# Expert layers of a transformer kernel: a region of rows per expert across parts of 8, 8 and 16 tiles

**Profiler page.** How to read it: one execution, slowest core, us unless ns; L and a number is a source line. 1 busy time by engine, 2 the same in 40 slices (tenths; PEclk the granted TensorE clock), 3 DMA queues, 4 the chain that set the end, 5 groups by cost and what they waited for, 6 DMA issues and landing times. The chain is left out here.

```text
span 3763.7 us, 77407 instructions
## 1 busy us (share of the span) xinstructions
PE 2870.1 (76%) x20969; PEld 2101.9 (56%) x20969; DVE 2418.0 (64%) x8183; ACT 2045.7 (54%) x4794; POOL 1098.7 (29%) x1397
## 2 busy tenths in 40 slices
PE   5888888554757658888897588829788888887784
PEld 3555555332446536666665478725555555566684
DVE  5888888846364448888878522243588788788422
ACT  4666666402411148888886244413688787753121
POOL 2222222002044321111110550341544454510614
PEclk8667767555869958778775699969687777768897
DMA  6000000000037500000000487716333333354564
GB/s 247 1 0 0 0 0 0 1 0 1 0 98 201 163 27 2 1 1 0 0 1 1 147 227 200 212 35 281 94 88 89 95 89 90 94 102 87 172 181 130
DMA packets 368862, 297.01 MB, mean 79 GB/s; under 512 B 163046, under 2 KB 314956, under 8 KB 367588
## 3 DMA queue, kind: packets, MB, share of 16 engines
q1 hardware_dynamic: 354276, 264.85, 24.6%
q0 software_dynamic: 14336, 29.39, 2.6%
HBM read 168.55 MB, written 125.57 MB: 78 GB/s over the span
## 5 line engine op out<-in xcount | busy, mean ns | idle before, releaser
L509 ACT ACTIVATE scratch<-scratch 128x256 f32<-128x256 f32 x1536 | 696.0, 502 | 346.3 <-POOL scratch L698 165.0
L417 PE MATMUL bank<-ident,scratch 128*128 128x128 f32 x3072 | 668.5, 356 | 99.1 <-DVE scratch L582 78.8
L417 PEld LDWEIGHTS bank<-ident,scratch 128*128 128x128 f32 x3072 | 431.9, 177 | 336.3 <-issue 195.4
L582 DVE SCALAR_TENSOR_TENSOR scratch<-bank,scratch 128x512 f16<-128x512 f32 x768 | 524.4, 683 | 58.2 <-ACT scratch L517 36.1
L406 PE MATMUL bank<-keep 48*128 48x256 bf16 x1536 | 370.7, 332 | 24.0 <-DVE scratch L1175 10.7
L464 PE MATMUL bank<-scratch,select 128*128 128x256 bf16 x2304 | 378.5, 311 | 7.1 <-POOL scratch L349 7.1
L436 PEld LDWEIGHTS bank<-scratch 128*128 128x128 f16 x6144 | 297.7, 105 | 116.7 <-DVE scratch L588 77.7
L436 PE MATMUL bank<-scratch 128*128 128x27 bf16 (+1 forms) x6144 | 290.8, 180 | 67.3 <-DVE scratch L588 64.1
L2011 POOL DMA_INDIRECT scratch<-answers,scratch x224 | 212.1, 947 | 419.1 <-DMA answers<-scratch 257.0
L1806 PE MATMUL bank<-scratch,arena 128*128 128x128 f32 x2464 | 333.6, 279 | 0.0
L517 ACT ACTIVATE scratch<-bank 128x512 f16<-128x512 f32 x512 | 300.7, 587 | 58.5 <-PE bank L417 57.2
(11 more groups left out here) (249 smaller groups left out, 4714.3 us busy)
## 6 DMA issues: line engine op xcount, KB each, us to landing
arena<-in_experts SPq DMA_DIRECT2D x176, 256.0 KB
numerators<-scratch SPq DMA_DIRECT2D x256, 168.0 KB
arena<-in_experts SPq DMA_DIRECT2D x132, 322.0 KB
relative_keys<-scratch SPq DMA_DIRECT2D x32, 832.0 KB, 3.5
scratch<-dispatched SPq DMA_DIRECT2D x308, 64.0 KB
answers<-scratch SPq DMA_DIRECT2D x308, 64.0 KB
arena<-relative_keys SPq DMA_DIRECT2D x128, 144.0 KB
scratch<-numerators SPq DMA_DIRECT2D x32, 312.0 KB, 3.6
```

The costliest lines, as they stand in the source:

```text
L417: ins = pe.transpose(self.b_tr[u % 2][:, (e * QT + kt) * P:(e * QT + kt + 1) * P], self.p[:, u % P_RING, e, self.pad + kt * P:self.pad + ( ...
L509: ins = act.activation(self.p[:, u % P_RING, e, self.numbers], self.s[:, u % S_RING, e, :], ACT.Exp, bias=self.ext[:, u % S_RING, e:e + 1] ...
L582: dve.scalar_tensor_tensor(self.pT[:, slot, 1, :], self.b_tr[u % 2][:, :], NUMERATOR_SCALE, self.pT[:, slot, 0, :], ALU.mult, ALU.subtract ...
```

**Starting point.**

- median of 3 runs: 3765.89 us (3760.68 to 3768.39)
- profiled execution, its own time: 3765.45 us
- its span in the profile: 3763.7 us
- PE (matmul) busy: 2870.1 us, 76%
- DVE busy: 2418.0 us, 64%
- ACT busy: 2045.7 us, 54%
- POOL busy: 1098.7 us, 29%
- transfers, mean: 79 GB/s
- row loads, L2030, and stores, L2034: 308 each, 64 KB each
- scatters, L2002, and gathers, L2011: 224 each

**Computes.**

```python
g = softmax(h @ Wr)
top2_w, top2_idx = top_k(g, 2)
top2_w = top2_w / sum(top2_w)
hid = relu(einsum('bsh,ehf->bsef', h, W1))          # f = 512
expert_out = einsum('bsef,efh->bseh', hid, W2)
out = sum(take_along_axis(expert_out, top2_idx) * top2_w)
```

**Patch.** The rows of an expert now form one region of 32 blocks in DRAM that runs on over all three parts, and the parts are 8, 8 and 16 tiles. Parts 0 and 1 compute only blocks that are sure to be full; all that is left comes in the last part, in the order of the tile that began it. Layers 1 and 3 have 9 + 16 + 46 = 71 blocks, layer 2 has 13 + 24 + 70 = 107. A block's place in DRAM is now a number that the kernel computes (`slot_i`), and SyncE reads it for the row load and again for the store. The answers of tiles 0 to 15, 16 to 23, 24 to 27 and 28 to 31 are gathered as four lists. The two DRAM buffers have 58,112 rows of 512 bytes each in place of 16,896, and all of them are still set to zero at the start.

```diff
-SPANS = (8, 16, 8)
+SPANS = (8, 8, 16)
 FIRST_TILE = [sum(SPANS[:h]) for h in range(len(SPANS))]
 WIDEST = max(SPANS)
-PADS = 8
+REGION = TOKENS // P
+REGION_LOG2 = 5
+GATHERED = (16, 24, 28, 32)
 W_RING, XB_RING, Y_RING, G_RING = 8, 8, 4, 8
 AHEAD = 3
-
-
-def blocks_of(experts, top):
-
-    return [tiles * top + experts for tiles in SPANS]
+GATHER_LAG, GATHER_PACE = 4, 0.6
+
+
+def full_blocks(tiles, experts, top):
+
+    return tiles * top - (experts - 1)
+
+
+def begun_blocks(tiles, experts, top):
+
+    return tiles * top + experts - 1
+
+
+def parts_of(experts, top):
+
+    ends = [full_blocks(FIRST_TILE[h] + SPANS[h], experts, top) for h in range(len(SPANS) - 1)]
+    ends.append(begun_blocks(TILES, experts, top))
+    return [end - start for start, end in zip([0] + ends, ends)]
+
+
+def rows_of(experts, top):
+
+    return (REGION * experts + parts_of(experts, top)[-1]) * P
...
     flat = lambda a: a.rearrange("p a b -> p (a b)")
-    answers = [(h, k, t) for h in range(len(SPANS)) for k in range(K) for t in range(SPANS[h])]
+    by_block = lambda a: a.rearrange("(n p) d -> n p d", p=P)
+    gathers = [(a, b, begun_blocks(b, E, K)) for a, b in zip((0,) + GATHERED, GATHERED)]
+    answers = [(T, k, end_, b - a) for a, b, end_ in gathers for k in range(K) for T in range(a, b)]
     part_of = lambda n: max(h for h in range(len(SPANS)) if first_block[h] <= n)
...
                     logits_of(h + 1)
@@ -1788,7 +1817,7 @@
             def owner_of(n):
                 h = part_of(n)
                 b = n - first_block[h]
-                return pe.value_load(owner_i[0:1, h, b:b + 1], min_val=0, max_val=E - 1)
...
+                    dve.tensor_tensor(mask_, hot_ke[:, 0, :], hot_ke[:, 1, :], ALU.add).then_inc(mask_ready, 1)
                 dve.wait_ge(e_ready, h + 1)
                 link(dve.tensor_reduce(total_, e_, AX.X, ALU.add))
                 link(dve.reciprocal(total_, total_))
                 link(dve.tensor_tensor(weight[:, tiles, :], e_, total_.unsqueeze(2).broadcast_to([P, HT, K]), ALU.mult))
 
                 dve.wait_ge(counts_full, h + 1)
-                link(dve.tensor_copy(flat(before[0][:, PADS:PADS + HT, :]), b_counts[h][:, 256:256 + HT * E]))
-                for n in range(4):
-                    s, frm, to = 1 << n, before[n % 2], before[1 - n % 2]
-                    link(dve.tensor_tensor(to[:, PADS:PADS + HT, :], frm[:, PADS:PADS + HT, :],
-                                           frm[:, PADS - s:PADS + HT - s, :], ALU.add))
-                dve.tensor_tensor(flat(rank_), b_counts[h][:, 0:HT * E], flat(before[0][:, PADS - 1:PADS - 1 + HT, :]), ALU.add)
-                link(dve.tensor_scalar(padded, before[0][:, PADS + HT - 1, :], float(P - 1), None, ALU.add))
-                link(dve.tensor_scalar(padded, padded, -P, None, ALU.bitwise_and))
-                link(dve.tensor_copy(starts[0][:, PADS:PADS + E], padded))
-                for n in range(4):
-                    s, frm, to = 1 << n, starts[n % 2], starts[1 - n % 2]
-                    link(dve.tensor_tensor(to[:, PADS:PADS + E], frm[:, PADS:PADS + E], frm[:, PADS - s:PADS + E - s], ALU.add))
-                ends = starts[0][:, PADS:PADS + E]
-                link(dve.tensor_tensor(rank_, rank_, every_tile(starts[0][:, PADS - 1:PADS - 1 + E]), ALU.add))
+                link(dve.tensor_tensor_scan(cum[:, 0:E * HT], goes_on[h][:, 0:E * HT], b_counts[h][:, 256:256 + HT * E], 0.0,
+                                            ALU.mult, ALU.add))
+                link(dve.tensor_tensor(rank_, b_counts[h][:, 0:HT * E], cum[:, 0:E * HT], ALU.add))
+                link(dve.tensor_tensor(by_expert(rank), by_expert(rank), base.unsqueeze(2).broadcast_to([P, E, HT]), ALU.add))
+                link(dve.tensor_tensor(picked_ke, hot_ke, rank_.unsqueeze(1).broadcast_to([P, K, E * HT]), ALU.mult))
                 for k in range(K):
-                    link(dve.tensor_tensor(picked_, hot_[:, k, :, :], rank_, ALU.mult))
-                    link(dve.tensor_reduce(place_[:, :, k], picked_, AX.X, ALU.add))
-                dve.tensor_scalar(place_u[:, tiles, :], place_, float(first_block[h] * P), None, ALU.add).then_inc(place_ready, 1)
-
-                link(dve.tensor_tensor(ended[0:1, 0:NB], first_slot[0:1, 0:NB].unsqueeze(2).broadcast_to([1, NB, E]),
-                                       ends[0:1, :].unsqueeze(1).broadcast_to([1, NB, E]), ALU.is_ge))
-                link(dve.tensor_reduce(owner[0:1, 0:NB], ended[0:1, 0:NB], AX.X, ALU.add))
-                dve.tensor_scalar(owner_i[0:1, h, 0:NB], owner[0:1, 0:NB], float(E - 1), None, ALU.min).then_inc(owner_ready, 1)
+                    ins = dve.tensor_reduce(place_[:, :, k], picked_ke[:, k, :].rearrange("p (e t) -> p t e", t=HT), AX.X, ALU.add)
+                link(ins)
+                dve.tensor_copy(place_u[:, tiles, :], place_).then_inc(place_ready, 1)
+
+                here = by_expert(cum)
+                last_part = h + 1 == len(SPANS)
+                if last_part:
+                    lists = LISTS
+                    dve.tensor_copy(counts[:, 0, :], carry)
+                    for n, tile in enumerate(GATHERED[1:]):
+                        ins = dve.tensor_tensor(counts[:, n + 1, :], carry, here[:, :, tile - 1 - FIRST_TILE[h]], ALU.add)
+                    link(ins)
+                else:
+                    lists = 1
+                    dve.tensor_tensor(base, base, here[:, :, HT - 1], ALU.add)
+                    link(dve.tensor_tensor(carry, carry, here[:, :, HT - 1], ALU.add))
+                    link(dve.tensor_copy(counts[:, 0, :], carry))
+                n_ = lists * E
+                by_list = lambda a: a[:, 0:n_].rearrange("p (s e) -> p s e", e=E)
+                link(dve.tensor_scalar(counts_i[:, 0:n_], flat(counts[:, 0:lists, :]), float(P - 1) if last_part else 0.0, None, ALU.add))
+                link(dve.tensor_scalar(counts_i[:, 0:n_], counts_i[:, 0:n_], -P, None, ALU.bitwise_and))
+                dve.tensor_copy(bound[:, 0, :], done_blocks)
+                link(dve.tensor_scalar(flat(bound[:, 1:1 + lists, :]), counts_i[:, 0:n_], 1.0 / P, None, ALU.mult))
+                link(dve.tensor_tensor(amount[:, 0:n_], flat(bound[:, 1:1 + lists, :]), flat(bound[:, 0:lists, :]), ALU.subtract))
+                link(dve.tensor_tensor_scan(end[:, 0:n_], ones_[:, 0:n_], amount[:, 0:n_], 0.0, ALU.mult, ALU.add))
+                link(dve.tensor_tensor(start[:, 0:n_], end[:, 0:n_], amount[:, 0:n_], ALU.subtract))
+
+                dve.tensor_scalar(begun[:, 0:n_], start[:, 0:n_], w["index"][:, :], None, ALU.is_le)
+                dve.tensor_scalar(ended[:, 0:n_], end[:, 0:n_], w["index"][:, :], None, ALU.is_le)
+                link(dve.tensor_tensor(offset[:, 0:n_], flat(bound[:, 0:lists, :]), start[:, 0:n_], ALU.subtract))
+                dve.tensor_tensor(begun[:, 0:n_], begun[:, 0:n_], ended[:, 0:n_], ALU.subtract)
+                link(dve.tensor_tensor(by_list(offset), by_list(offset), regions.unsqueeze(1).broadcast_to([P, lists, E]), ALU.add))
+                link(dve.tensor_tensor(taken[:, 0:n_], begun[:, 0:n_], offset[:, 0:n_], ALU.mult))
+                link(dve.tensor_reduce(slot_f[:, h:h + 1], taken[:, 0:n_], AX.X, ALU.add))
+                link(dve.tensor_scalar(slot_i[:, h:h + 1], slot_f[:, h:h + 1], w["index"][:, :], float(REGION * E), ALU.add, ALU.add))
+                link(dve.tensor_scalar(expert_i[:, h:h + 1], slot_i[:, h:h + 1], REGION_LOG2, None, ALU.arith_shift_right))
+                dve.tensor_scalar(expert_i[:, h:h + 1], expert_i[:, h:h + 1], float(E - 1), None, ALU.min).then_inc(owner_ready, 1)
+                if not last_part:
+
+                    link(dve.tensor_scalar(taken[:, 0:E], start[:, 0:E], -1.0, float(NBs[h]), ALU.mult, ALU.add))
+                    link(dve.scalar_tensor_tensor(taken[:, 0:E], taken[:, 0:E], 0.0, amount[:, 0:E], ALU.max, ALU.min))
+                    link(dve.tensor_tensor(done_blocks, done_blocks, taken[:, 0:E], ALU.add))
                 dve.wait_ge(owner_ready, h + 1)
...
             def combine(i):
-                h, k, t = answers[i]
-                T, slot = FIRST_TILE[h] + t, i % G_RING
+                T, k, _, tiles = answers[i]
+                slot = i % G_RING
                 dve.wait_ge(g_full[slot], 16 * (i // G_RING + 1))
                 if k:
-                    dve.wait_ge(g_used, i - SPANS[h] + 1)
+                    dve.wait_ge(g_used, i - tiles + 1)
                 dve.scalar_tensor_tensor(m.x[:, T, :], g[:, slot, :], weight[:, T, k:k + 1], m.x[:, T, :], ALU.mult,
                                          ALU.add).then_inc(g_used, 1)
 
+            combined_at, at = [], 0.0
+            for _, _, end_, _ in answers:
+                at = max(at + GATHER_PACE, end_ + GATHER_LAG)
+                combined_at.append(at)
             done = 0
             take_turned(0)
             for n in range(blocks):
@@ -1982,8 +2047,7 @@
                     gate(n)
```

(98 more changed lines are left out.)

**Estimate beforehand.** SyncE's queue was taken to bound the expert layers. 3766 + 144 (blocks) - 56 (tails) + 5 (routing) = 3859 us; the forecast was 3855 us, with 8 chances in 10 for 3790 to 3925.

**Outcome.** The kernel now needs 2.7% more time.

The changed kernel takes 3863.2 us (median of 4 runs, 3861.92 to 3873.48) against 3764.36 us before. The ratio is 1.0268, with a 95% interval of 1.0247 to 1.0289: slower. The profiled execution took 3861.92 us, with a span of 3860.1 us.

A forecast was written before the change was run, and what follows sets the result against it.

The forecast's parts named there:

- step that each added read lengthens the round: SyncE's queue, expert layers: three reads per round in place of one, so 2.06 us becomes about 3.4 us.
- 3.5 less 0.16: SyncE's round: 2.06 + 2 x 0.72 = 3.5 us, less 2 x 0.08 if row and store issues take 0.35.
- the queue sets the pace with no wait in it: Expert layers: SyncE's three issues take 2.06 us a round, store to store, without waits, and set the pace.
- The blocks' total: Three expert layers: 249 blocks at 3.4 us plus layer starts, 862 us against 718, so +144 us.
- 5 us a layer for the start: Start of the blocks in each expert layer: some 5 us a layer, included in the 862 us.
- The tails: Gathers after each expert layer's last block: shorter last list saves about 16, 16 and 24 us, 56 in all.
- the dozen that had been counted on: Gathers left after the last block: a last list of only 8 or 12, and a few in the ring.
- Routing: Routing in the expert layers: longer chain of small VectorE operations, about 1 us a part, perhaps +5 us in all.
- the zeroing of the larger buffers: Layer 0: larger buffers are zeroed while transfers are idle, counted at nothing.
- The other outcome that was named: Expert layers: added reads overlap or cost little, round stays 2.06 us, total 3575 us; faster given 0.08.
- TensorE losing its full clock in the longer gaps: TensorE, expert layers: lower clock in longer gaps would make the kernel slower than forecast; no size or own chance given.

**Why the prediction was nearly on the number, with two errors that cancelled.**

**Main cause: two more register reads in SyncE's queue for every block.** SyncE issues three transfers for each block, weights, rows and store, and its queue set the pace of the expert layers already, with an undisturbed round, from the issue of one store to that of the next, of 2.06 us. The change makes the addresses of rows and store numbers that must be read from a tile, and the round is 3.36 us. With those two reads and their addresses taken away from the changed kernel (its expert layers then load zeros and gather what was never stored) it took 3630.3 us in one run, in place of 3863.2 and under the 3760.8 of the kernel before; with the reads put back but unused, 3773.3. So of the 233 us, 143 come with the reads and 90 with the use of their values as addresses. One unused read per block added to the kernel before cost 96 us. The prediction's step that each added read lengthens the round, to about 3.4 us, held; its own terms, 3.5 less 0.16, come to 3.34.

**The queue was not the only limit before.** The forecast took it that the queue sets the pace with no wait in it. That is true of the round of 2.06 us, but from turn to turn the kernel before took 2.36 us on the mean, and among its blocks SyncE waited 107 us for other engines, 52 of them in layer 2. In the changed kernel these waits are 24 us and the mean is 3.34, close to the round of 3.36. So the two reads added 1.30 us to the round and 0.98 us to a block. The forecast's number didn't suffer, as it set the new round against the measured 718.4 us and not against 305 rounds of 2.06.

**The blocks' total was sized too large.** The prediction had 249 blocks at 3.4 us plus 5 us a layer for the start, 862 us, and so +144. Measured were 820.8 us, +102.4. Ten of the 41 us are 3.36 against 3.4. Ten more are counting: between 249 turns in three layers lie 246 intervals. The rest is the start, charged at 15 us: 246 rounds of 3.36 make 826.6, so the starts, net of the first rounds that have no store yet and so are shorter, and of the waits, gave some 6 us back in place of costing 15. This last part is arithmetic and not an experiment.

**The tails.** The last list of answers is gathered by GpSimd only after the last store. The prediction took off 56 us because this list falls from 16 or 24 gathers to 8 or 12. From the last turn to the last addition the three layers went from 119.5 to 73.4 us, 46.1 less. The mechanism was right. In layer 3, 16 gathers were still issued after the last turn, more than the dozen that had been counted on.

**Routing.** Counted at 5 us for a longer chain of small VectorE operations; measured, -0.5 us from the router's first matmul to the first turn, over three layers. The new chain costs nothing that shows there: 0.9 and 0.8 us in layers 1 and 3, and 2.2 less in layer 2.

**The step that failed: the zeroing of the larger buffers was counted at nothing, because layer 0 leaves the transfers idle.** It cost 44 us: the first router matmul of layer 1 starts at 1109.1 us in place of 1065.2. With nothing but the larger, zeroed buffers the kernel before took 3809.2 us against 3760.8, and its layer 0 started 38.8 us late. The transfers did run beside other work, but their issue did not: SyncE's queue took 34.7 us to issue the last six of twelve, while the transfers before them were still under way, and a barrier of all engines stands behind these issues. The trace before had a hint of it: the last two zeroing issues took 2.21 us, the two before them 0.91.

That the total came out within 8 us of the 3855 forecast, and 4 of the sum of 3859, is luck: a term that was 41 us too large stood beside one of 44 us that was missing, and 10 us too much taken off for the tails beside 5 too much added for the routing. The other outcome that was named, that the reads hide behind other work and the time falls to about 3575, did not happen; with the reads taken away the kernel took 3630.3 us, its 44 us of late start included. The forecast also named TensorE losing its full clock in the longer gaps as a way to a slower kernel, and the granted clock did sag. The blocks of layer 1, before and after (stretch, its length, each engine's busy us, then the granted clock, the share of the transfer engines and GB/s):

```profile
1102.00:1300.00 198.00, 147.43 (x1117) 132.06 (x1118) 84.52 (x289) 33.03 (x86) 80.28 (x85) 0.97 0.70 197
```

```profile
1147.00:1377.00 230.00, 141.54 (x894) 128.13 (x894) 74.17 (x247) 26.64 (x69) 85.82 (x91) 0.85 0.48 140
```

The mean of the stretch falls from 0.97 to 0.85 of the 2.4 GHz level. It cost nothing that shows: SyncE's rounds are 3.36 us all the same, and TensorE was busy 142 of 230 us, at its slower pace too. In layers 2 and 3 the fall is smaller, from 0.99 to 0.94 and to 0.90.

**What to carry to other kernels.**

Where a queue issues transfers in a fixed rhythm, add up its own instructions per round, the register reads too, though no engine counts them as busy; if that sum is the round, each new run-time address lengthens every round that has no wait in it, and work saved elsewhere must be set against it. Compare the round with the mean interval too: where the mean is longer, as 2.36 us against 2.06 here, the waits take up a part of what is added. Before an address becomes a run-time number, ask whether one read can serve several issues; the expert's number here is worked out from the block's place, so the three reads made for a block carry one piece of information. They fall into three different rounds, though, eight apart from first to last, and a kernel that reads it once and keeps it wasn't tried. A transfer that nobody waits for can still hold up a kernel, by the time that its issue takes ahead of a barrier.

**What the runs showed of the hardware.**

A register read in SyncE's queue makes the gap ahead of the next issue 0.63 us in place of 0.04 when its value isn't used (0.59 more), and 0.77 us when the value is the issue's address (0.73 more). The Trainium skill, page "DMA: Bandwidth & Descriptors", section "Latency and other measured facts", puts the floor of such a load at about 600 ns; by that rule the unused read should cost 0.6 us, and the trace agrees with 0.59. The record of the load itself lasts only 0.27 us, and with the register operation and the assert behind it 0.44 us, whether the value is used or not (0.147 or 0.152 us for the register operation). So the price is read from the gap and not from the records.

The issue behind a read is shorter: 0.32 us with a fixed address and 0.34 to 0.36 with an address from a register, against 0.43 for a fixed one with no read ahead of it. The net price of a read in a round was therefore 0.45 to 0.46 us unused (rounds of 2.52 us with one and 2.96 with two, against 2.06) and 0.65 used (3.36 with two).

Issuing large transfers took longer behind others that were still under way: of twelve zeroing transfers of up to 5.2 MB each the first six took 5.75 us to issue and the last six 34.70 us, while the transfer engines moved 421 GB/s on the mean from 30 to 80 us. The kernel before issued its four in 0.91 us for the first two and 2.21 us for the last two. What in the queue holds the issue back, the runs do not show.
